# Two of six floors of each batch's hyperbolic products, written as a ScalarE relu that reads PSUM

**Profiler page.** The page is one execution under the profiler, slowest core; times in us unless marked ns, Lnnn a source line. Parts: engine busy times, 40 slices in busy tenths (PEclk is TensorE's granted clock), DMA queues, the critical chain, the costliest instruction groups (busy, mean ns, idle before and its releaser), DMA issues.

```text
span 1019.8 us, 18367 instructions
## 1 busy us (share of the span) xinstructions
PE 656.6 (64%) x5466; PEld 521.1 (51%) x5466; DVE 781.3 (77%) x2356; ACT 592.7 (58%) x868; POOL 562.6 (55%) x969
## 2 busy tenths in 40 slices
PE   2640367887777867958868859788972502956850
PEld 1320045665655645736646647567862501956740
DVE  5798899999799799889979979999647600656561
ACT  3541968678677767766777866876434100534441
POOL 2250465855836747648546655635136077577753
PEclk9785558989987969979879778789995555979895
DMA  8131021121111111111211211112100025444310
GB/s 264 47 63 20 0 42 22 23 42 22 23 36 26 22 21 34 28 21 21 41 22 21 41 22 21 21 22 83 27 1 0 0 106 195 150 133 133 115 36 12
DMA packets 88053, 50.48 MB, mean 49 GB/s; under 512 B 69403, under 2 KB 82078, under 8 KB 87984
## 3 DMA queue, kind: packets, MB, share of 16 engines
q1 hardware_dynamic: 81968, 32.82, 14.3%
q0 software_dynamic: 6016, 16.92, 5.0%
HBM read 21.12 MB, written 12.35 MB: 33 GB/s over the span
## 4 chain that ended last, share of the span: by engine, by line
DVE 40%; PE 22%; issue 15%; POOL 11%; ACT 9%; DVEq 1%; DMA 1%; ACTq 0%; POOLq 0%; SPq 0%
DVE za L1435 12%; PE yps L816 9%; DVE za L1442 7%; DVE zb L1413 5%; PE tra L794 4%; DVE za L1449 3%; POOL out_x L651 3%; ACT za L1153 3%; POOL rows_d L637 3%; PE tra L790 2%; POOL zb L657 2%; PE score L717 1%; PE score L737 1%; POOL var L657 1%; ACT pt L1126 1%
## 5 line engine op out<-in xcount | busy, mean ns | idle before, releaser
L1435 DVE SCALAR_TENSOR_TENSOR za<-za,acb 128x256 f32<-128x256 f32 (+1 forms) x512 | 212.1, 479 | 2.9 <-ACT za L1119 2.9
L816 PE MATMUL yps<-pt,vone 128*72 128x128 f32 x1536 | 199.4, 286 | 0.0
L737 PE MATMUL score<-opd 32*128 32x128 f16 (+1 forms) x1024 | 87.7, 275 | 166.3 <-DVE mxs L1442 97.3
L816 PEld LDWEIGHTS yps<-pt,vone 128*72 128x72 f32 x1536 | 181.6, 151 | 6.6 <-issue 3.8
L1442 DVE CUSTOM_DVE_ANT_0 za<-score,za 128x256 f32<-128x256 f32 (+1 forms) x512 | 150.4, 354 | 21.4 <-DVE za L1435 19.5
L556 POOL CAST mterm<-mxs 128x4 bf16<-128x4 f32 (+1 forms) x96 | 48.2, 502 | 193.5 <-DVE mxs L1442 180.0
L737 PEld LDWEIGHTS score<-opd 32*128 32x128 f16 x1024 | 32.1, 98 | 221.6 <-DVE mxs L1442 110.1
L1413 DVE TENSOR_SCALAR zb<-score 128x1024 f32<-128x1024 f32 x96 | 113.1, 1218 | 29.3 <-issue 25.6
L794 PE MATMUL tra<-ident,za 128*128 128x128 f32 x768 | 134.0, 303 | 0.0
L1153 ACT ACTIVATE za<-zb 128x1024 f32<-128x1024 f32 x96 | 100.4, 1046 | 35.0 <-DVE zb L1413 34.8
L1126 ACT ACTIVATE pt<-tra 128x512 f32<-128x512 f32 x192 | 106.6, 595 | 15.0 <-PE tra L794 12.6
(11 more groups left out here) (213 smaller groups left out, 1205.2 us busy)
## 6 DMA issues: line engine op xcount, KB each, us to landing
rows_d<-za SPq DMA_DIRECT2D x1, 5280.0 KB, 21.3
za<-rows_d SPq DMA_DIRECT2D x10, 528.0 KB, 3.8
za<-in_w,zb POOLq DMA_INDIRECT x40, 3.8
out_x<-zb,za POOLq DMA_INDIRECT x40, 2.3
xin<-in_x SPq DMA_DIRECT2D x1, 512.0 KB, 5.0
opd<-stk SPq DMA_TRANSPOSE x32, 4.3
rows_d<-big,zb POOLq DMA_INDIRECT x32, 2.4
big<-in_wo SPq DMA_DIRECT2D x1, 256.0 KB
```

Source lines behind the costliest of these rows:

```text
L737: last = nc.tensor.matmul(bank2[:, col:col + width], opd[32 * r:32 * r + 32, par, kind, 0, tt, g, :], opd[32 * r:32 * r + 32, par, kind, 1 ...
L816: last = nc.tensor.matmul(yps[0:YW, col:col + P], vflat[:, par, t, first:first + YW], pt[:, k % 4, n * P:(n + 1) * P], start=(k == 0 and n ...
L1435: last = V.scalar_tensor_tensor(v, v, acb[:, par, tt * H + h:tt * H + h + 1], v, ALU.mult, ALU.mult)
```

**Old kernel.**

| | before |
|---|---|
| median of 3 runs | 1026.7 us (1025.67 to 1027.18) |
| profiled execution | 1021.7 us |
| its span in the trace | 1019.8 us |
| VectorE busy | 781.3 us (77%) |
| ScalarE busy | 592.7 us (58%) |
| TensorE busy, matmuls | 656.6 us (64%) |
| VectorE busy in 250 to 350 us | 90.67 us |
| ScalarE busy in 250 to 350 us | 73.36 us |
| mean granted TensorE clock | 0.803 |

**Computes.**

```python
inner = -jnp.einsum('bhti,bhsi->bhts', q_hyp[..., :1], k_hyp[..., :1]) + jnp.einsum('bhtd,bhsd->bhts', q_hyp[..., 1:], k_hyp[..., 1:])
mdot = jnp.maximum(-inner, 1.0 + 1e-06)
dist = jnp.arccosh(mdot)
scores_hyper = -(dist * dist) / curv_k
scores = (1.0 - alpha) * scores_euclid + alpha * scores_hyper
...
attn = jax.nn.softmax(scores, axis=-1) * spike_mask
```

**Patch.** Floors 1 and 3 of each batch are issued on ScalarE: a relu of the products minus the floor value, read from the PSUM tile. What VectorE's form adds after the maximum is folded into the biases of the two roots that follow, so those come from a small tile (`edge`), filled by VectorE ahead of the loop. ScalarE issues the relu of a chunk directly before that chunk's root pair. The release of a score tile by floor 1 or 3 is signalled by ScalarE (`wa_ok`). The order of `items` is the same.

```diff
     CHUNKS = [(0, (0, 1), (0, 1, 2, 3)), (0, (2, 3), (0, 1, 2, 3)), (1, (0, 1), (0, 1)),
               (1, (2, 3), (0, 1)), (1, (0, 1), (2, 3)), (1, (2, 3), (2, 3))]
     NC_ = len(CHUNKS)
+    ACT_FLOORS = (1, 3)
+    LEAST = (M_MIN - 1.0) * HS * HS
     HALVES = 2 * NC_
     ZV = 4
     ZP = NC_ - ZV
...
+        edge = sb("edge", [P, 3])
...
+        wa_ok = sem("wa_ok")
+        edge_ok = sem("edge_ok")
...
                         ("floor", 5), ("mix", 2), ("mix", 3), ("mix", 4), ("mix", 5)]
             return [("floor" if work else "mix", c) for c in range(NC_)]
 
+        def floors(s, c):
+
+            mine = [n for n in range(NC_) if n not in ACT_FLOORS]
+            if c in ACT_FLOORS:
+                return wa_ok, s * len(ACT_FLOORS) + ACT_FLOORS.index(c) + 1
+            return w_ok, s * len(mine) + mine.index(c) + 1
+
         def steps(eng, step):
 
             step(0, 0, has_prev=False, has_two=False)
...
                 if free is not None:
                     at, (used, n) = free
                     if used == "floor":
-                        pe.wait_ge(w_ok, at * NC_ + n + 1)
+                        pe.wait_ge(*floors(at, n))
                     else:
                         pe.wait_ge(sc_ok, (at - 1) * NC_ + n + 1)
                 if kind == "floor":
...
                         if has_two and c in (0, 5):
 
                             act.wait_ge(t_ps, (s - 2) * HALVES + (10 if c == 0 else 12))
-                        act.wait_ge(w_ok, s * NC_ + c + 1)
-                        nc.scalar.activation(za[:, par, c, :], zb[:, c, :], ACT.Sqrt,
+                        low, high = 0.0, 1.0
+                        if c in ACT_FLOORS:
+                            act.wait_ge(m_ps, s * NC_ + c + 1)
+                            if has_prev:
+                                act.wait_ge(z_ok, (s - 1) * ZV + c + 1)
+                            pos = items(has_prev, work).index(("floor", c))
+                            nc.scalar.activation(zb[:, c, :], score[pos % 2][:, :], ACT.Relu,
+                                                 bias=edge[:, 0:1]).then_inc(wa_ok, 1)
+                            low, high = edge[:, 1:2], edge[:, 2:3]
+                        act.wait_ge(*floors(s, c))
+                        nc.scalar.activation(za[:, par, c, :], zb[:, c, :], ACT.Sqrt, bias=low,
                                              scale=0.5 / (HS * HS)).then_inc(s1_ok, 1)
                         act.wait_ge(s1_ok, s * NC_ + c + 1)
-                        nc.scalar.activation(zb[:, c, :], zb[:, c, :], ACT.Sqrt, bias=1.0,
+                        nc.scalar.activation(zb[:, c, :], zb[:, c, :], ACT.Sqrt, bias=high,
                                              scale=0.5 / (HS * HS)).then_inc(s_ok, 1)
                     nc.scalar.preload_act_table_set("natural_log_exp_and_others")
                 if not work:
...
             lengths_root(1)
 
             factors(1)
+            act.wait_ge(edge_ok, 3)
             act.wait_ge(xs_zero, 16)
             steps(act, step)
 
...
                                 curv[:, 2:3, :].broadcast_to([P, t.stop - t.start, H]), ALU.mult).then_inc(fac_ok, 1)
                 dve.wait_ge(fac_ok, part + 1)
 
+            V.memset(edge[:, 0:1], -M_MIN * HS * HS).then_inc(edge_ok, 1)
+            V.memset(edge[:, 1:2], 0.5 * LEAST / (HS * HS)).then_inc(edge_ok, 1)
+            V.memset(edge[:, 2:3], 1.0 + 0.5 * LEAST / (HS * HS)).then_inc(edge_ok, 1)
             bias_x(0, 0)
             bias_x(1, 1)
             lengths(0)
...
                     for n in sums.get(pos, ()):
                         add_roots(s, par, n)
                     if kind == "floor":
-                        floor(s, c, score[pos % 2], has_prev)
+                        if c not in ACT_FLOORS:
+                            floor(s, c, score[pos % 2], has_prev)
                     else:
                         mix(s - 1, 1 - par, c, score[pos % 2])
                     if has_two and (pos == 11 or (not work and pos == 3)):
```

**Effect.** Run time went up by 2.1%.

The changed kernel takes 1046.69 us (median of 4, 1045.23 to 1046.93) where the kernel before takes 1026.18 us (median of 4, 1022.68 to 1027.18): the ratio is 1.0209, with a 95% interval of 1.0184 to 1.0235. The profiled execution's span grew from 1019.8 to 1044.5 us, 4 us more than the medians did, because the profiled execution of before was one of its quicker ones. So a sum over the trace can differ from the medians by some us.

The account below looks back on a forecast made before the run. The prediction took VectorE as the loop's limit, with idle time on ScalarE; 14 us saved against 19 and 2 us added gave, by its sum, about 6 us more. It predicted 1032 us, between 1018 and 1042, slower at 0.62.

Parts of the forecast that it names:

- 14 us saved against 19 and 2 us added: Whole kernel: six odd loop steps save 14 us, eight or nine even or unstalled steps add 19, the first step 2.
- took VectorE as the limit and ScalarE's idle time as spare: Batch loop: VectorE works without a break but for a stall each two-step pass; it loses 2.3 us of floors per step.
- Floor 3's relu was to be hidden in both kinds of step: Even and odd steps: floor 3's relu is followed by mix 1, so it should be hidden.
- Floor 2 was to come 3.3 us late in an even step: Even step: floor 1's late relu holds score1; only floor 3's 1.1 us comes back, so the step grows about 2.2 us.
- Six stalled steps were to save 2.3 us each: Odd steps of the loop: VectorE's 4.8 us stall lets ScalarE catch up, so 2.3 us are saved in each.
- forecast 2: First step: ScalarE limits it, so the change adds 2 us there.
- one more even step at 2.2 us: Steps outside the loop without the stall: counted with the even steps, each growing by about 2.2 us.

**Why the prediction was wrong.**

The forecast was about 6 us slower, 1032 us, at most 1042; it is 20.5 us slower, 1046.7 us. The direction was right, the size wrong by more than three times. (The forecast's own terms, 14 us saved against 19 and 2 us added, give 7 us and not 6.)

**The main cause.** In each step ScalarE runs two stretches one behind the other: first the root pairs of the six chunks, with the new relus among them, then logarithms and exponentials in exchange with TensorE and GpSimd. The forecast took VectorE as the limit and ScalarE's idle time as spare; that was the step that failed. VectorE did set the pace of a usual quiet step of before (one without VectorE's stall at the start of a pass of the loop), but by 1.0 us only: the root stretch took 14.7 us, with 1.0 us of waiting for VectorE in it, the second stretch 22.7 us, the step 37.4 us. Of the 8.0 us that ScalarE was idle in such a step, 6.8 us lay in the second stretch, where the roots can't use them. The change adds 2.64 us of work to the root stretch (two relus of 1.10 us, and about 0.1 us for each root that now takes its bias from a tile). 1.0 us of it replaces the waiting, and 1.6 us remain: 39.0 us. That is what the common quiet step took with one block of TensorE's work moved so that floor 5 isn't late. It is also what a quiet step took with floors 4 and 5 on ScalarE in place of 1 and 3, where its second stretch had the common 22.7 us; that kernel took 1031.8 us. Short copies of 2.6 us per step on ScalarE among the roots, with every floor left on VectorE, made the kernel of before 1.1% slower (1037.5 us; 2.4 us more in a quiet step, 1.8 us of it in the root stretch); the same copies among the exponentials 0.37% (1028.8 us).

**Floor 3's relu was to be hidden in both kinds of step.** It wasn't, and this is the second cause, about as large as the first. Floor 3 holds score0, and so floor 4's products; behind these TensorE has a turn of an older chunk in its order (its transposes, 2.7 us), and only then floor 5's products. Before, the turn ran while VectorE was in mix 1. Now VectorE waits 1.8 to 2.1 us for floor 5 in each step. That costs a quiet step 1.0 us of waiting in ScalarE's root stretch, which grows to 17.3 us, and 0.45 us in the second stretch, 23.16 us where it was 22.71 us, because TensorE then waits 0.45 and 0.35 us for VectorE's late mixes. With 1.6 us from the relus and 1.4 us from this, the quiet step went from 37.4 to 40.4 us. With the turn moved ahead of the wait the kernel took 1033.6 us, 13 us less than the changed one.

**Floor 2 was to come 3.3 us late in an even step (the second of a pass), and the step to grow by 2.2 us.** The lateness was there, if smaller: from floor 0 to floor 2 VectorE took 10.24 us, 7.48 us before, so 2.8 us more, with 4.16 us of waiting. The growth of a quiet step, 2.7 us on average and 3.0 us where TensorE ran at 2.4 GHz through the first 9 us of the second stretch in both kernels, came near the forecast by luck: with the turn moved VectorE still waited 4.66 us for floor 2, and ScalarE's roots went on without a pause. Where only floor 1 was moved the lateness did cost, for ScalarE then waited 2.0 us in its root stretch for the late floors, and the kernel took 1051.5 us.

**Six stalled steps were to save 2.3 us each.** A stalled step is the first of a pass of the loop, where VectorE stands still for some us. There are five, as the first of the six passes shows no stall, and they save 1.2 us each, 5.9 us where 14 us were forecast. One of them, from one end of mix 5 to the next, went from 43.4 to 42.0 us: VectorE's stall after mix 5 was 2.1 us shorter, and floor 3's absence brought 1.1 us; but mix 0 took longer by as much as floor 1 had, and the wait before floor 5 took 1.8 us back. With that wait removed, by the turn moved, the stalled steps saved 3.0 us each; with floors 4 and 5 on ScalarE instead, 2.5 us. So the forecast's saving was real, and the missed wait consumed more than half of it.

**Steps outside the loop.** The first step grew by 2.7 us, forecast 2. The last root stretch, 13.6 us before, took 17.3 us, and from its start to the end of the kernel it is 4.4 us more in all; this had been counted as one more even step at 2.2 us.

**One engine price.** The two biased roots took 1.15 us each where the unbiased take 1.04 and 1.06 us. The Trainium skill, "ScalarE: Activation LUTs", section "What ACT_TABLE_LOAD costs", says that each per-partition pointer operand adds about 93 ns; the trace agrees (0.09 to 0.11 us). The same page of the Trainium skill, section "Table sets: the hidden batching unit", has relu in every table set; the trace agrees, as no table load stands before the relu at 416.79 us.

**What to carry to other kernels.**

Before giving work to the engine with idle time, find the stretch of that engine in which the work must stand, and count only the idle time of that stretch: two engines that are 77% and 58% busy can be within 1 us of each other as the limit of a step of 37 us, as here. When a buffer's release moves to another engine, follow the engine that waits for the buffer through its whole program order: here the cost came two products later, from a turn that the earlier release had hidden. Costs of single holds don't add: with only floor 3 on ScalarE the kernel took 1043.9 us, with only floor 1 1051.5 us, with both 1046.7 us.

**What the runs showed of the hardware that was not expected.**

The eight instructions of VectorE that weight a chunk of mix 0 or mix 1 (the same 128x128 shapes) took 2.18 us in one place and up to 7.31 us in another of the same kernel (the one with floors 4 and 5 on ScalarE). The trace shows what ran beside them. Where they took 2.18 us, GpSimd had none of its long instructions that write stk running; in the changed kernel three groups that took 6.4 us had them beside for 6.1 to 6.2 us of it, and two that took 5.5 us for 5.0 us. It was so in the stalled step above, whose mix 0 grew by 1.2 us. Two groups of 3.4 us had none beside. No run took GpSimd's work away, so the cause isn't shown by experiment.

The stretch of exponentials comes in two lengths in the kernel before, and the trace sorts them by TensorE's granted clock in the first 9 us of the stretch. In the eight stretches of 22.71 to 22.75 us the clock was 1.00 of full speed; in the six of 24.16 to 24.37 us it was 0.50 or, as the mean of the 9 us, 0.81. One of each, by the view of windows (the number behind VectorE's, ScalarE's and GpSimd's busy times is the clock):

```profile
413.87:422.87 9.00, 8.73 (x87) 7.29 (x87) 8.79 (x26) 7.12 (x12) 6.51 (x11) 1.00 0.07 15
214.96:223.96 9.00, 6.89 (x53) 5.82 (x54) 8.55 (x25) 6.17 (x10) 6.96 (x12) 0.81 0.00 0
```

With copies among the roots the stretches at a mean clock of 0.62 took 24.9 to 25.1 us. So part of what those copies cost is TensorE at its slower clock, and not the copies' own time; in the changed kernel thirteen of fourteen stretches ran at 1.00, and the clock isn't why it was slower there. The mix of the two lengths differs from kernel to kernel, which is why single steps of equal kernels can't be compared one by one.

VectorE's stall at the start of a pass, in which it waited for nothing that the profile shows, was 4.8 to 5.3 us in the kernel before and 2.7 to 3.0 us in the changed one. Why it became shorter stays open.

TensorE's granted clock was 1.00 of full speed, 2.4 GHz, from 405 to 412 us of the kernel after, and 0.50, 1.2 GHz, from 417.9 to 427 us, after a wait of 6.08 us for the relu with no matmul. The turn of chunk 5 then ran in matmul groups of 0.61 and 1.06 us that take 0.39 and 0.61 us elsewhere. The kernel before has the same slow groups there (404.12 and 404.53 us), so the slower clock isn't new, but since the change it lies in VectorE's way. The Trainium skill, "TensorE: Matmul & The Clock Gate", section "Part 1: The HAM clock gate", gives 1.2 GHz for the idle state and 2.4 GHz for the busy one; the trace agrees, with stretches at 0.50 and 1.00.
